# A graph network layer on one core: in odd steps the edges' first layer moved behind the last node layer

**Trace summary.** How to read it: one execution, slowest core, us unless ns; L and a number is a source line. 1 busy time by engine, 2 the same in 40 slices (tenths; PEclk the granted TensorE clock), 3 DMA queues, 4 the chain that set the end, 5 groups by cost and what they waited for, 6 DMA issues and landing times.

```text
span 886.7 us, 31125 instructions
## 1 busy us (share of the span) xinstructions
PE 858.3 (97%) x8293; PEld 763.1 (86%) x8293; DVE 728.7 (82%) x3043; ACT 436.9 (49%) x936; POOL 648.6 (73%) x604
## 2 busy tenths in 40 slices
PE   6799999999999999999999999999999999999985
PEld 6678889898898898988989889889898898988974
DVE  7338888888888888888888888888888888888875
ACT  1334554554545555455455454555545545545455
POOL 6777777777777777777777777777777777777400
PEclk9699999999999999999999999999999999999998
DMA  4488889998899998988989898898899999988862
GB/s 99 107 205 214 217 225 234 225 226 223 233 212 230 235 216 229 234 217 223 232 226 227 221 235 221 219 235 214 231 233 217 226 233 223 229 222 234 207 163 63
DMA packets 384846, 188.79 MB, mean 213 GB/s; under 512 B 186393, under 2 KB 368898, under 8 KB 384817
## 3 DMA queue, kind: packets, MB, share of 16 engines
q1 hardware_dynamic: 150333, 78.72, 37.8%
q10 hardware_dynamic: 215668, 90.44, 37.0%
q0 software_dynamic: 18816, 19.31, 10.0%
HBM read 136.58 MB, written 51.75 MB: 212 GB/s over the span
## 4 chain that ended last, share of the span: by engine, by line
PE 94%; DVE 2%; issue 1%; ACT 1%; ACTq 0%; DMA 0%; SPq 0%; DVEq 0%
PE ps_nh L831 21%; PE ps_msg L805 11%; PE ps_nh L797 11%; PE ps_msg L778 10%; PE ps_s L729 7%; PE ps_eh L746 5%; PE ps_new L814 5%; PE ps_node L787 5%; PE ps_eh L766 3%; PE ps_er L738 3%; PE ps_er L708 3%; PE ps_eh L760 2%; PE ps_s L760 2%; PE ps_eh L748 1%; PE ps_eh L747 1%
## 5 line engine op out<-in xcount | busy, mean ns | idle before, releaser
L604 POOL DMA_INDIRECT sender<-in_x,gather_ids x196 | 247.9, 1265 | 59.8 <-issue 59.8
L600 POOL DMA_INDIRECT edge_recv<-in_x,gather_ids x196 | 198.2, 1011 | 64.7 <-issue 59.1
L609 POOL DMA_INDIRECT edge_recv<-in_x,gather_ids x196 | 200.5, 1023 | 59.7 <-issue 58.5
L1028 ACT ACTIVATE nhid<-ps_nh,bn_c 128x512 f32<-128x512 f32 x196 | 135.3, 690 | 174.7 <-PE ps_nh L831 127.7
L831 PE MATMUL ps_nh<-onehot,windows 128*128 128x128 f32 x1568 | 217.2, 282 | 0.0
L831 PEld LDWEIGHTS ps_nh<-onehot,windows 128*128 128x128 f32 x1568 | 190.1, 192 | 16.7 <-issue 16.6
L1349 DVE SCALAR_TENSOR_TENSOR sum_t<-ps_msg,bn_c,node_t 128x512 f32<-128x512 f32 x98 | 73.6, 751 | 66.0 <-PE ps_msg L805 65.9
L1355 DVE BATCH_NORM_STATS2 stats<-ps_new 128x6 f32<-128x64 f32 x784 | 112.2, 216 | 3.8 <-PE ps_new L814 3.8
L797 PEld LDWEIGHTS ps_nh<-node_t,wn_xx 64*128 64x128 f32 x1568 | 95.5, 188 | 22.6 <-issue 19.2
L797 PE MATMUL ps_nh<-node_t,wn_xx 64*128 64x128 f32 x1568 | 109.1, 279 | 4.8 <-ACT nhid L1028 4.8
L778 PE MATMUL ps_msg<-we2n,ehid 128*128 128x128 f32 x784 | 107.6, 281 | 0.7 <-ACT ehid L993 0.7
(11 more groups left out here) (135 smaller groups left out, 1336.7 us busy)
## 6 DMA issues: line engine op xcount, KB each, us to landing
windows<-messages SPq DMA_DIRECT2D x784, 65.0 KB
messages<-rec ACTq DMA_DIRECT2D x97, 260.0 KB
xt<-in_x ACTq DMA_DIRECT2D x195, 128.0 KB
out<-res ACTq DMA_DIRECT2D x97, 256.0 KB
xwin<-in_x SPq DMA_DIRECT2D x196, 96.0 KB
edge_recv<-in_edge_attr ACTq DMA_DIRECT2D x97, 128.0 KB
edge_recv<-in_x,gather_ids POOLq DMA_INDIRECT x392
rel_b<-rels SPq DMA_DIRECT2D x49, 128.0 KB
```

The costliest lines, as they stand in the source:

```text
L600: pool.indirect_dma_start(out=edge_recv[:, s, u, D:2 * D], out_offset=None, in_=x, in_offset=bass.IndirectOffsetOnAxis(ap=gather_ids[:, s, ...
L604: pool.indirect_dma_start(out=sender[:, s, u * D:(u + 1) * D], out_offset=None, in_=x, in_offset=bass.IndirectOffsetOnAxis(ap=gather_ids[: ...
L609: pool.indirect_dma_start(out=edge_recv[:, s, u, D:2 * D], out_offset=None, in_=x, in_offset=bass.IndirectOffsetOnAxis(ap=gather_ids[:, s, ...
L1028: act.activation(nhid[:, w, :], ps_nh2[w][:, :], ACT.Relu, bias=bn1_c[:, 0:1]).then_inc(n_relu, 1)
```

**Old kernel.**

| what | us |
|---|---|
| median of 3 runs | 891.23 (889.62 to 891.47) |
| the profiled execution | 888.42 |
| its span in the trace | 886.7 |
| TensorE matmul busy | 858.3 (97%) |
| VectorE busy | 728.7 (82%) |
| GpSimd busy | 648.6 (73%) |
| ScalarE busy | 436.9 (49%) |
| TensorE's share of the chain that ended last | 94% |
| TensorE's granted clock, share of full speed | 0.987 |

**Reference program.**

```python
def layer(x, edges, senders, receivers):
    edge_in = concatenate([edges, x[receivers], x[senders]], axis=-1)
    h = relu(edge_in @ We1 + be1)                 # 192 -> 128
    new_edges = h @ We2 + be2                     # 128 -> 64
    agg = segment_sum(new_edges, receivers, num_segments=100000)
    h2 = relu(concatenate([agg, x], axis=-1) @ Wn1 + bn1)   # 128 -> 128
    return h2 @ Wn2 + bn2                         # 128 -> 64

x = layernorm(x + layer(x, edge_attr_64, src, dst))
```

**Change tried.** In an odd step with both edges and nodes, TensorE does `hide_picked`, the edges' first layer, behind `new_nodes` and ahead of the message sum of the node half's first bank, where it was ahead of `hide_x`. ScalarE does the two copies that it reads (`copy_picked`) behind the copy of x (`copy_nodes`) and the relu of the second bank, where they were first. Odd steps without nodes, and all even steps, keep their order, and so does everything on the other engines.

```diff
@@ TensorE, step(i), for s in range(2)
                             add_messages(h - 1, 1 - s, 1)
                         if edges_too and s == 0:
                             hide_edges(i, s)
-                        elif edges_too:
+                        elif edges_too and not nodes_too:
                             hide_picked(i)
                         if nodes_too:
                             hide_x(h, s, first)
                         if has_half(i, s, -1):
                             pe.wait_ge(rec_made, 2 * i + s if edges_too else EG)
                             new_nodes(h - 1)
+                        if edges_too and nodes_too and s == 1:
+                            hide_picked(i)
                         if nodes_too:
                             pe.wait_ge(windows_in[s], 16 * BLOCKS * (i - 1))
                             pe.wait_ge(onehot_made, h + 1)
@@ ScalarE, step(i), for s in range(2)
                             copy_edges(i, s)
                             if not nodes_too:
                                 halve_receivers(i)
-                        elif edges_too and s == 1:
+                        elif edges_too and s == 1 and not nodes_too:
                             copy_picked(i)
                         if nodes_too:
                             copy_nodes(h, s, first or half_is(i, s, 1))
                         if has_half(i, s, -1):
                             relu_nodes(h - 1, 1, half_is(i, s, 1))
+                        if edges_too and nodes_too and s == 1:
+                            copy_picked(i)
                         if has_half(i, s, -2):
                             root_nodes(h - 2, half_is(i, s, 2))
                         if s == 1 and edges_too:
```

**Estimate beforehand.** TensorE was taken to bound the kernel; 0.85 + 0.07 + 0.1 - 0.2 = 0.82 us per odd step, 47 times, is 38.5 us more: 930 us, range 919 to 941.

**After the run.** Slower: a run takes 5.8% more time than it did.

The kernel after takes 941.82 us (940.07 to 943.48), the one before, run beside it, 890.42 us: 1.0585 times as long, with a 95% interval of 1.0561 to 1.0608. That is 51.4 us slower. It lies 0.8 us above the forecast range of 919 to 941. The two profiled executions lie further apart than these medians, 943.48 and 888.42 us.

The account below looks back on a forecast made before the run.

Parts of the forecast that it names:

- this mechanism: Odd steps with edges and nodes: x's layer waits for the second bank's relu, no longer covered; 0.85 us each.
- The way it named to be no slower: Later in the pair, TensorE already waits on a transfer or VectorE, taking back 0.85 us; about 891 us, chance 0.03 within 0.2%.
- copying x ahead of the two edge copies doesn't help: ScalarE in odd steps: copying x first gains nothing, since the relu waits for the message sum L831, not the copy.
- 0.07 us more in x's layer: x's layer (L797) in odd steps: its group takes 1.16 instead of 1.09 us, as in the last node steps.
- 0.1 us more where the edges' layer comes to stand behind the nodes' last layer: Edges' first layer behind the narrow L805 in odd steps: may gain 0.1 us in length, an estimate.
- 0.20 us back at the message sum: First bank's message sum (L831), now behind the edges' layer: may take 0.89 instead of 1.09 us.
- the edges' relu should still finish, narrowly, under the following message sum: ScalarE's edges' relu in odd steps: still ends during the following L831, narrowly; no time added for it.

**Why the prediction had the cause and missed the size.**

**The main cause.** The change made the kernel 51.4 us slower (941.82 against 890.42 us), mainly because TensorE now stands idle in each of 47 odd steps, 0.76 us from the end of the second bank's message sum to the start of x's layer, while ScalarE runs that bank's relu (0.69 us); before, the edges' first layer filled that time with 1.43 us of work. Two runs show it. With three quarters of this relu's columns left out (0.37 us long) the wait fell from 0.78 to 0.46 us and the kernel took 928.57 us, 1.044 instead of 1.0585 times the kernel before; the same cut in the kernel before gave 0.9983 times. The prediction named this mechanism, gave the wait 0.85 us from the last node steps, which already ran in this order, and expected 930 us in a range of 919 to 941. The way it named to be no slower, that the wait is taken back later in the pair, didn't come: the waits later in the pair grew.

**TensorE's order, not ScalarE's.** With TensorE's reordering alone, ScalarE keeping its old order, the kernel took 947.78 us, 1.066 times before. So the move on TensorE carries the loss. The prediction said that copying x ahead of the two edge copies doesn't help, since the relu waits for the message sum. There it was wrong: ScalarE's new order saves about 6 us, since with the edge copies ahead the relu comes later and TensorE stands 0.91 instead of 0.78 us.

**The seams.** A seam is the time that a group of matmuls takes more or less by what stands ahead of it. The prediction expected 0.07 us more in x's layer, 0.1 us more where the edges' layer comes to stand behind the nodes' last layer, and 0.20 us back at the message sum that no longer follows that layer. The chains show 0.07, 0.08 and -0.20 us. For the 0.1 us it had no row, so that this term came out is in part luck. The Trainium skill, in TensorEngine Tiling (Array Packing), section Key Properties, says that changing the tiling mode drains TensorE; the trace agrees in that the message sum takes 1.09 us behind the 64-column group and 0.89 us behind a full-width one, though no run here took that seam apart.

**The step that failed.** The prediction put at nothing what comes behind the moved layer on ScalarE: it said that the edges' relu should still finish, narrowly, under the following message sum, and had no term for anything after that. The relu did finish there, at 465.51 us, 0.16 us before that sum's end, but not early enough. The weight loads of the edges' second layer, which need what it wrote, began 0.14 us later against that sum's end than before, and the layer takes 1.06 instead of 0.92 us: 0.14 us in each pair. And ScalarE starts the next loads behind that relu. Starting them takes it until 466.87 us, so the first bank's relu, whose input was there at 465.67, begins at 467.04, the copies for the even step come late, and TensorE's first matmuls there take 0.70 instead of 0.43 us: 0.27 us in each pair. With these loads started ahead of the edges' relu the 0.27 us went, and the kernel took 930.63 us, 1.0458 times before. The Trainium skill, in Perfetto Trace Analysis, section DMA Instruction — HWDGE (DVE, Sync), says that the sequencer is free for its next instruction only at the end of the reported window of a transfer's start; the trace agrees, with 1.31 us for the two starts of x and the relu 0.17 us behind them.

**The sum.** Predicted for a pair: 0.85 + 0.07 + 0.1 - 0.2 = 0.82 us. Measured in a middle pair: 0.78 (the wait with 0.02 us of the message sum) + 0.07 + 0.08 - 0.20 = 0.73 us for the same terms, and 0.14 + 0.27 = 0.41 us for the two that were left out, 1.14 us in all. The first and last pairs lose less, and all 47 together lost 51.4 us where 38.5 were forecast. Split in the same proportion, that is some 33 us for the terms named and 18 us for those left out. That the time came only 0.8 us out of the range is in part luck: the terms named were 0.09 us too high in each pair, about 4 us, which hid a part of what was missing.

**The 0.14 us is a wait, but taking it away pays nothing.** With the turning back of the sums put ahead of the edges' second layer, the kernel took 939.47 us, 1.056 times before, which can't be told from the change: TensorE then stood 0.18 us for ScalarE's copies in the even step, as ScalarE needed 4.28 us from the start of the edges' relu to the end of those copies, against 4.29 us with the change. So it was ScalarE's queue that paced this stretch, and the 0.14 and the 0.27 us are what TensorE waited for it in two places. With the loads started early as well, that layer fell from 1.06 to 0.89 us in the odd step, and rose from 0.92 to 1.13 us in the even one, where it now waited for VectorE's sum; 932.38 us against 930.63 with the early loads alone.

**What stays open.** Of the 0.76 us, the cut relu tested 0.32. Not tried was an order that covers the whole relu with other work and keeps the edges' layer where the change put it; that all of the 0.76 us would come back is worked out from the trace and from the cut relu, not measured.

**What to carry to other kernels.**

Work that stands between a producer and a wait is cover for what the other engine does meanwhile: before moving it, look in the trace for a place where the two already follow each other without it, here the last steps, and take the wait from there (0.85 us forecast, 0.76 measured). Then follow the moved work's own consumer down the queue of the engine that runs it: a step that is done in order and comes a little later delays what stands behind it, transfer starts too, and here that was more than a third of what a middle pair lost (0.41 of 1.14 us). Where several engines have little slack, a wait taken away in one place may be given back in another: here two edits that each removed their wait gave together no more than one of them (932.38 us, and 930.63 us with the early loads alone).

**What the runs showed of the hardware that was not expected.**

Starting transfers holds ScalarE's computing: the two starts of x took 1.31 us (465.56 to 466.87), and in the kernel after a relu whose input was there at 465.67 us began only behind them, at 467.04. With the loads started ahead of the edges' relu instead, while ScalarE waited for TensorE anyway, that relu began 0.04 us after its input, and the kernel took 930.63 instead of 941.82 us.

TensorE's clock fell once near the end: in the profiled execution of the kernel after, behind 2.73 us in which TensorE stood, the granted clock was 0.50 (1.2 GHz) from 910.75 to 916.74 us and x's layer took 2.08 us, where in the kernel before, behind 2.24 us at the same place, it was 1.00 and the layer took 1.16. Of the 55.0 us between the two spans 2.9 lie there, and not in the reordered steps.
